# First recurrence of a two-sequence decoder: its jobs moved ahead of other work, its four terms added by TensorE

**Profile.** The page is one execution under the profiler, slowest core; times in us unless marked ns, Lnnn a source line. Parts: engine busy times, 40 slices in busy tenths (PEclk is TensorE's granted clock), DMA queues, the critical chain, the costliest instruction groups (busy, mean ns, idle before and its releaser), DMA issues. The chain is left out here.

```text
span 450.9 us, 7394 instructions
## 1 busy us (share of the span) xinstructions
PE 372.1 (83%) x2791; PEld 207.1 (46%) x2791; DVE 270.0 (60%) x577; ACT 210.0 (47%) x359; POOL 126.8 (28%) x119
## 2 busy tenths in 40 slices
PE   2777788798979989778798878676888898989986
PEld 1543333344445443324355543253544454755555
DVE  3765643666656471556644686548887658468345
ACT  2354556445536432225566352233454566345634
POOL 5000000145543052000000134011685564346600
PEclk9988999999999996889999998989998999999999
DMA  7600000010000000000001000000000000000000
GB/s 208 177 1 2 0 2 1 1 48 1 0 1 2 0 2 0 0 0 3 3 2 48 0 1 0 0 2 0 1 2 0 1 1 1 2 0 1 1 2 23
DMA packets 9688, 6.16 MB, mean 14 GB/s; under 512 B 3755, under 2 KB 8758, under 8 KB 9654
## 3 DMA queue, kind: packets, MB, share of 16 engines
q1 hardware_dynamic: 9654, 5.69, 4.8%
HBM read 5.39 MB, written 0.26 MB: 13 GB/s over the span
## 5 line engine op out<-in xcount | busy, mean ns | idle before, releaser
L1258 DVE TENSOR_REDUCE mxw<-PS 128x2 f32<-128x1024 f32 x48 | 58.5, 1221 | 24.2 <-PE PS L640 23.9
L1029 ACT ACTIVATE Pc<-PS 128x1024 f32<-128x1024 f32 x48 | 49.0, 1022 | 23.1 <-PE PS L668 21.9
L554 POOL TENSOR_TENSOR Psum<-Pc 128x512 f32<-128x512 f32 x24 | 30.9, 1289 | 101.9 <-ACT Pc L1029 101.3
L1255 DVE TENSOR_REDUCE mx<-PS 128x4 f32<-128x1024 f32 x32 | 39.0, 1223 | 27.0 <-PE PS L633 26.9
L696 PE MATMUL ACC<-Pc,V 128*64 128x256 f32 x384 | 52.2, 393 | 0.0
L556 POOL TENSOR_TENSOR Psum<-Psum,Pc 128x512 f32<-128x512 f32 x22 | 27.9, 1267 | 39.2 <-ACT Pc L1029 38.9
L1029 ACT ACTIVATE Ps<-PS 128x1024 f32<-128x1024 f32 x32 | 32.7, 1022 | 12.0 <-PE PS L652 11.0
L696 PEld LDWEIGHTS ACC<-Pc,V 128*64 128x64 f32 x384 | 23.5, 136 | 24.1 <-issue 15.8
L708 PE MATMUL PS<-ones_h 128*128 128x512 f16 x122 | 30.3, 395 | 2.1 <-DVE Khl_a L1307 2.0
L568 POOL TENSOR_TENSOR mid<-mid 128x256 f32<-128x256 f32 x2 | 1.4, 725 | 100.5 <-ACT mid L1134 100.5
L557 POOL TENSOR_TENSOR Psum<-Psum,Pc 128x512 f32<-128x512 f32 x22 | 28.0, 1272 | 1.7
(11 more groups left out here) (286 smaller groups left out, 716.0 us busy)
## 6 DMA issues: line engine op xcount, KB each, us to landing
Qm<-mrow SPq DMA_DIRECT2D x64, 0.5 KB, 1.7
wq_c<-in_c_Wq_dram SPq DMA_DIRECT2D x1, 512.0 KB, 5.3
spread<-in_c_Wo_dram SPq DMA_DIRECT2D x1, 512.0 KB
Pc<-in_ctx_dram SPq DMA_DIRECT2D x1, 384.0 KB, 4.5
wk_c<-in_c_Wk_dram SPq DMA_DIRECT2D x1, 384.0 KB, 6.5
wv_c<-in_c_Wv_dram SPq DMA_DIRECT2D x1, 384.0 KB, 7.4
csth<-in_const_dram SPq DMA_DIRECT2D x1, 320.0 KB, 4.9
x<-in_x_dram SPq DMA_DIRECT2D x2, 128.0 KB, 2.4
```

What stands on the lines that cost most here:

```text
L554: alone(v.tensor_tensor(t, p[:, :, 0, :], p[:, :, 1, :], ALU.add), "sums_done")
L1029: e = A(to, src.rearrange("p a c -> p (a c)"), ACT.Exp, scale=PHASES[name].scale)
L1255: last = v.tensor_reduce(to, src.rearrange("p e (t s) -> p e t s", t=2), AX, ALU.max)
L1258: last = v.tensor_reduce(to, src, AX, ALU.max)
```

**Timings so far.**

| | us |
|---|---|
| median of 3 runs (lowest, highest) | 452.13 (451.67, 454.27) |
| the profiled execution | 452.82 |
| its span from first to last instruction | 450.9 |
| TensorE busy, share | 372.1, 83% |
| VectorE busy, share | 270.0, 60% |
| ScalarE busy, share | 210.0, 47% |
| GpSimd busy, share | 126.8, 28% |
| mean granted TensorE clock (1 is 2.4 GHz, 0.5 is 1.2 GHz) | 0.966 |

**Task.**

```python
def step(state, inp):
    qt, kt, vt, bt = inp
    kk = kt[..., :, None] * kt[..., None, :]
    bb = bt[..., None, None]
    state = state * (1.0 - bb * kk) + bb * (vt[..., :, None] * kt[..., None, :])
    out_t = jnp.einsum('bhij,bhj->bhi', state, qt)
    return (state, out_t)
```

**Patch.**

- The plan. `dn` is cut in two jobs, `dn` and `dn2` (the part after ACT's root), and both stand ahead of `dg`. In `ends` the new order is: rv of sequence 1, sp0, V6, zT, sp1, out, V7, sp2, ln, sp3, K4 with its low half, oT, ln2, dl, xt, K5 (high), dl2, yT, dp of sequence 1, low half of K5, dout, ln4, K6 (high), ln24, xt4, dn of sequence 1, low half of K6, dn2 of sequence 1. K7 with its low half moves into part `three`, just before `dt` of sequence 1; `dp`, `dn`, `dn2` leave that part.
- The sum over j. For sequence 0 POOL only multiplies; each product goes to a place of its own (`d_terms`), and TensorE adds and transposes in one: 16 products of 128 x 128 with the identity into one bank, four after each `d_prod`. For sequence 1 POOL adds as before. ACT's wait for `d_added` goes, and ACT's `dp` of sequence 1 waits for `oT` instead of `dout`.
- `prep`: the 8 wide products first, then (mixer only) the waits for the classes and the 8 one-row products.
- The two memsets of V8 go from POOL to the start of VectorE.
- WARM: 18 products ahead of xt of sequence 1 go, 6 ahead of oT come, yT and xt4 have 8 instead of 12.

```diff
@@ schedule
-        15: [dp, rt_], 16: [dg, dn], 18: [dt]})
-    ends = [rv_] + [s0] + K1[4] + [zT_, s1] + V1[6] + [out_] + ln_ + [s2] + K1[5] + [s3] + ln2_ + V1[7] + xt_ + [oT, dl] + K1[6] \
-        + [dl2, yT] + K1[7] + [dout] + ln4 + ln24 + xt4
+        15: [dp, rt_], 16: [dn, dn2, dg], 18: [dt]})
+    ends = [rv_, s0] + V1[6] + [zT_, s1, out_] + V1[7] + [s2] + ln_ + [s3] + K1[4] + [oT] + ln2_ + [dl] + xt_ + K1[5][:1] \
+        + [dl2, yT, dp_] + K1[5][1:] + [dout] + ln4 + K1[6][:1] + ln24 + xt4 + [dn_] + K1[6][1:] + [dn2_]
-        -9: [dp], -8: [dg, dn], -5: [dt], -4: [s0], -2: [s1], 0: [s2], 2: [s3], 4: [oT], 5: [dl], 6: [dl2],
+        -8: [dg_], -5: K1[7] + [dt], -4: [s0], -2: [s1], 0: [s2], 2: [s3], 4: [oT], 5: [dl], 6: [dl2],
@@ WARM
-    job("rt", "mixer", 0): 6, job("dt", "", 0): 16, job("xt", "", 1, 3): 18, job("yT", "", 0): 12, job("xt", "", 0, 4): 12,
+    job("rt", "mixer", 0): 6, job("dt", "", 0): 16, job("oT"): 6, job("yT", "", 0): 8, job("xt", "", 0, 4): 8,
@@ decoder
-        d_acc = wq2["cross0"]
+        d_terms = [wq2["cross0"][:], d_kq, d_kbv, d_q[1]]
@@ gpsimd
-            alone(v.memset(V8, 0.0), "pool_set")
-            alone(v.memset(V8.rearrange("p t h c -> p (t h) c")[:, :, 8:9], 1.0), "v8_set")
-                        alone(v.tensor_tensor(d_acc[:], d_st, q_, ALU.mult), "d_prod")
-                    else:
-                        alone(v.tensor_tensor(q_, d_st, q_, ALU.mult), "d_prod")
-                        alone(v.tensor_tensor(d_acc[:], d_acc[:], q_, ALU.add), "d_added")
+                    alone(v.tensor_tensor(d_terms[u], d_st, q_, ALU.mult), "d_prod")
+                    if b == 1 and u > 0:
+                        alone(v.tensor_tensor(d_terms[0], d_terms[0], d_terms[u], ALU.add), "d_added")
@@ tensor, prep
-                            mm(to, w["h"][:, unit], hl16[:, b, 0, X * S:(X + 1) * S], start=True, stop=False)
-                            last = mm(to, w["l"][:, unit], hl16[:, b, 1, X * S:(X + 1) * S], start=False, stop=not classes)
-                            if classes:
+                            mm(to, w["h"][:, unit], hl16[:, b, 0, X * S:(X + 1) * S], start=(uu == 0), stop=False)
+                            last = mm(to, w["l"][:, unit], hl16[:, b, 1, X * S:(X + 1) * S], start=False, stop=not classes and uu == 1)
                     if classes:
                         pe.wait_ge(sem("cls_done"), 1)
                         pe.wait_ge(sem("csth_in"), 16)
@@ tensor, oT
+                    for m in range(4 if b == 0 else 0):
+                        pe.wait_ge(sem("d_prod"), m + 1)
+                        if m == 0:
+                            dst = take(j)
+                        for e in range(2):
+                            for t in range(2):
+                                last = mm(dst[:, 0, t * P:(t + 1) * P], d_terms[m][:, e * S + t * P:e * S + (t + 1) * P], ident,
+                                          start=(m == 0 and e == 0 and t == 0), stop=(m == 3 and e == 1 and t == 1))
@@ scalar
-                        after(act, "dout")
+                        after(act, "oT")
-                    if u >= 3:
-                        act.wait_ge(sem("d_added"), 3 * b + u - 2)
@@ vector
+            then(v.memset(V8, 0.0))
+            v.memset(V8.rearrange("p t h c -> p (t h) c")[:, :, 8:9], 1.0).then_inc(sem("v8_set"), 1)
+                elif kind == "dn2":
```

More of the change, by code:

```diff
@@ L152, in delta @@
 def delta(b):
-    return norm_jobs(3, b) + [job(k, "", b) for k in ("dp", "dg", "dn", "dt")] + \
+    return norm_jobs(3, b) + [job(k, "", b) for k in ("dp", "dg", "dn", "dn2", "dt")] + \
         [job("sp", "", b, m) for m in range(4)] + [job(k, "", b) for k in ("oT", "dl", "dl2", "yT", "dout")]
@@ L578, in _ @@
                     q_ = d_q[u % 2]
-                    if u == 0:
-                        if b == 1:
-                            after(pool, "oT")
-                        alone(v.tensor_tensor(d_acc[:], d_st, q_, ALU.mult), "d_prod")
-                    else:
-                        alone(v.tensor_tensor(q_, d_st, q_, ALU.mult), "d_prod")
-                        alone(v.tensor_tensor(d_acc[:], d_acc[:], q_, ALU.add), "d_added")
-                    if u == 3:
-                        alone(v.tensor_tensor(d_acc[:, 0:S], d_acc[:, 0:S], d_acc[:, S:2 * S], ALU.add), "d_sum")
+                    if u == 0 and b == 1:
+                        after(pool, "oT")
+                    alone(v.tensor_tensor(d_terms[u], d_st, q_, ALU.mult), "d_prod")
+                    if b == 1 and u > 0:
+                        alone(v.tensor_tensor(d_terms[0], d_terms[0], d_terms[u], ALU.add), "d_added")
+                    if b == 1 and u == 3:
+                        alone(v.tensor_tensor(d_terms[0][:, 0:S], d_terms[0][:, 0:S], d_terms[0][:, S:2 * S], ALU.add), "d_sum")
                 elif kind == "tern":
@@ L770, in _ @@
                     classes = name == "mixer"
+                    dst = take(j)
+                    for X, w in enumerate((spread_k, spread_q)):
+                        for uu in range(2):
+                            to, unit = dst[:, X, uu * S:(uu + 1) * S], slice((2 * u + uu) * P, (2 * u + uu + 1) * P)
+                            mm(to, w["h"][:, unit], hl16[:, b, 0, X * S:(X + 1) * S], start=(uu == 0), stop=False)
+                            last = mm(to, w["l"][:, unit], hl16[:, b, 1, X * S:(X + 1) * S], start=False, stop=not classes and uu == 1)
                     if classes:
@@ L773, in _ @@
                         pe.wait_ge(sem("csth_in"), 16)
[L774 to L777, removed]
-                            mm(to, w["h"][:, unit], hl16[:, b, 0, X * S:(X + 1) * S], start=True, stop=False)
-                            last = mm(to, w["l"][:, unit], hl16[:, b, 1, X * S:(X + 1) * S], start=False, stop=not classes)
-                            if classes:
+                        for X, rows in enumerate((cls_k, cls_q)):
+                            for uu in range(2):
                                 for c, r in enumerate((R_POS, R_NEG)):
-                                    last = mm(to, csth[0:1, r:r + P], rows[0:1, c, b, :], start=False, stop=(c == 1))
+                                    last = mm(dst[:, X, uu * S:(uu + 1) * S], csth[0:1, r:r + P], rows[0:1, c, b, :],
+                                              start=False, stop=(uu == 1 and c == 1))
                     last.then_inc(sem("ring"), 1)
@@ L926, in _ @@
                 elif kind == "oT":
-                    pe.wait_ge(sem("d_sum"), b + 1)
-                    dst = take(j)
-                    turn_tokens(dst[:, 0, :], lambda t: d_acc[:, t * P:(t + 1) * P]).then_inc(sem("ring"), 1)
+                    if b == 1:
+                        pe.wait_ge(sem("d_sum"), 1)
+                        dst = take(j)
+                        last = turn_tokens(dst[:, 0, :], lambda t: d_terms[0][:, t * P:(t + 1) * P])
+                    for m in range(4 if b == 0 else 0):
+                        pe.wait_ge(sem("d_prod"), m + 1)
+                        if m == 0:
+                            dst = take(j)
+                        for e in range(2):
+                            for t in range(2):
+                                last = mm(dst[:, 0, t * P:(t + 1) * P], d_terms[m][:, e * S + t * P:e * S + (t + 1) * P], ident,
+                                          start=(m == 0 and e == 0 and t == 0), stop=(m == 3 and e == 1 and t == 1))
+                    last.then_inc(sem("ring"), 1)
                 elif kind == "yT":
@@ L1401, in _ @@
                         .then_inc(sem("dve_side"), 1)
+                elif kind == "dn2":
+                    heads = lambda r: r.rearrange("p (a d) -> p a d", d=8)
+                    over = lambda r, n: r.unsqueeze(2).to_broadcast([P, n, 8])
                     dve.wait_ge(sem("d_root"), b + 1)
```

5 lines of the change are left out of this document (3 added, 2 removed).

**Estimate beforehand.** Bound in the middle stage by a chain: the first sequence's recurrence with norm, gate and projection. Start 1.1, prep 1.5 and 1.6, middle stage 9.85 sum to 14.05 us: 438.1 from the median of 452.1, range 433.5 to 444.5.

**Outcome.** Run time went down by 3.7%.

| | before | after | forecast |
|---|---|---|---|
| median of the runs (lowest, highest) | 452.49 (451.67, 454.27) | 436.48 (432.25, 437.89) | 438.1 (433.5 to 444.5) |
| ratio, 95% interval | | 0.9626 (0.9551 to 0.9701) | 0.969 |
| profiled execution, its span | 452.82, 450.9 | 432.25, 430.5 | |
| TensorE, VectorE, GpSimd busy | 372.1, 270.0, 126.8 | 358.3, 267.5, 120.7 | |
| mean granted clock, profiled execution | 0.966 | 0.988 | |

Four per cent faster, inside the range. The profiled execution of the kernel after is its fastest; the other three took 435.58 at a mean granted clock of 0.98, and 437.38 and 437.89 at 0.973. Taken again beside the experiments, the same kernel gave 434.26 (432.92 to 435.29, six runs). So the gain is 16.0 to 18.7 us by medians, and the pair of profiles, one of them the fastest execution, shows 20.4 of span.

A forecast was written before the change was run, and what follows sets the result against it.

The forecast's parts named there:

- The bound and its mark: Middle stage, 245 to 297 us: bound by a chain; behind the second sequence's transposes (304.45) later stages move whole.
- Start: VectorE's start: without POOL's memset, first normed tile near 6.1 instead of 7.24; gain 1.1 us, bounds 0.4 and 1.4.
- Prep: TensorE's four preps: wide products fill the wait for classes, 1.5 us; fewer weight switches in three later preps, 1.6 us.
- The third term: Behind the first prep: if filling the hole keeps the clock up, V and K give up to 3.3 us; not counted.
- first rival: The clock stays up where it fell, also after prep: up to 3.3 us more, 435 us; chance 0.12.
- Norm and transposes: First sequence's dn and dt: dn ahead of dg, transposes start at 252.0 when the products of ones end; 1.2 us gained.
- Rounds and sum: First sequence's scans and oT: last scan ends 270.8, total gain 2.9 us; oT's copy at 273.25, total 5.1 us.
- Tail: From dl2 to the second transposes: K6 goes behind, yT gains 8.6 us; transposes at 294.6 against 304.45, total 9.85.
- clock falls in oT: Rival: last four products, xt, K5, dp of sequence 1, dout and K6 at half speed; 5 us, so 443; chance 0.15.
- slower: Rival: TensorE enters the attention's stage at half the clock and doesn't recover; 455 us, chance 0.04.
- The rivals on the other side: No gain in the middle, 447.9 us, chance 0.07; attention stage at half clock, 455 us, chance 0.04.
- the earlier recurrence only makes VectorE wait elsewhere: Rival: second stage held by its own attention work, only start and prep gain; 447.9 us, chance 0.07.

The follow-up runs named there:

- the old order: Changed kernel with the list of jobs and products of ones as before; sum on TensorE, prep and start stay changed: 444.14 us, ratio 0.9815.
- the filled hole alone: Kernel before with 21 products of ones in front of the first prep instead of 14, nothing else: 448.79 us, ratio 0.9925.
- prep alone: Kernel before with only the new order of products in prep: 441.28 us, ratio 0.9792.
- The extended burst: 21 instead of 14 products of ones before the first prep: changed kernel with prep's old order 439.46 us, kernel before 448.79 us.
- the shorter burst: Changed kernel with 4 instead of 12 products of ones ahead of dt of sequence 1: 433.3 us, ratio 0.959.
- K7 later: Changed kernel with K7 and its low half one step later, behind dt of sequence 1: 435.35 us, ratio 0.9621.

**Why the prediction was right, and where it was not.**

**The bound and its mark: right.** The middle stage is a chain, and behind the second sequence's transposes the later stages moved whole: from there to the end it took 146.45 before and 145.2 to 145.5 in seven of the kernels tried, whatever was changed ahead (147.2 with the old order and 146.3 with the filled hole alone). The 1.2 not forecast is clock: 0.96 in the third stage of the earlier trace rows, 1.00 after, and prep alone, with the old order, shows 145.3 too.

**Start: 1.1 forecast, 1.5 in this pair.** The tile came at 5.76, and at 5.55 to 6.13 in the nine profiles with this start, so the forecast's 6.1 lies at their edge. It let POOL's next memset hold VectorE until 5.5. Up to prep it is worth 0.7 to 1.4 over all the profiles; the rest of this pair's 2.7 is clock between 24 and 27 us that the forecast didn't have.

**Prep: the mechanism right, the size wrong.** Forecast 3.1; measured 7.4 between the burst and dn with prep alone, 7.6 in this pair. The terms: first prep 1.5, measured 1.87. Three later ones 1.6, measured 2.3 to 2.8, of which 3 times 0.61 are the switches, as read from the earlier trace rows. The third term, V and K at full clock, 3.3, stood in the text but was priced as a rival with 0.12. The extended burst shows it at 3.2 and 3.35 in the traces. So forecast and first rival held together, and the step that failed is this term, left out of the sum at a chance of 0.12: the earlier trace rows had shown both the hole of 1.66 and the half clock right behind it, and the forecast itself let the hole shrink to 0.7. Taken as likeliest, the sum would have been 17.35, and the time 434.8.

**Norm and transposes: 1.2 forecast, 1.34 measured**, and for the reason given: the burst of 16 ended at 241.77, the tokens were ready at 241.29.

**Rounds and sum.** Counted from the dt transposes, the end of the last scan was forecast at 18.8 and came at 18.9; oT's copy 21.3, came 21.6. These steps were right to 0.3.

**Tail.** yT forecast at 25.3; 26.8 in the profiled execution, 25.6 in the repeated one. That is the rival *clock falls in oT*, in the one and not in the other, at 1.5 us and not 5: it hit K5 and the burst behind it, and the granted clock was back at 1.00 from 275 us. It was mis-sized because it let the fall last up to K6; within the burst of eight in front of yT (2.11, where 1.89 is the full-clock time) it was back. Second transposes forecast at 42.6, came at 43.6 and 43.8; without the one fall of the clock that each execution had (K5 in the one, the burst of twelve in the other) both would be at about 42.5. So the order of work in the tail was forecast to 0.2, and the 1.0 is clock.

**Range and total.** The measured 436.48 stands 1.6 below the forecast and 434.26 for the same kernel 3.8 below, near the lower end. In the pair of profiles the shift is 20.4 where 14.05 was forecast, a miss of 6.35: ahead of prep 1.55, first prep 0.4, the clock behind it 3.2, the later preps 0.9, norm 0.15, behind the second transposes 1.15, and the tail 1.0 the other way. That the first median came within 1.6 of the forecast is partly luck: two of its four executions had a mean clock of 0.973 and took 437.4 and 437.9, the profiled one 0.988, and in which stages the slower ones lost it no trace shows. The sum left out clock both ways, gained behind prep and lost elsewhere. The last lines of the forecast give *slower* 0.03 where its own list gave 0.04; nothing hangs on it.

**The rivals on the other side fell.** The attention stage ran at 1.00. That the earlier recurrence only makes VectorE wait elsewhere is wrong for the change. One step on, both kernels that brought the second transposes 2.2 and 4.0 earlier gained nothing that can be measured, but not because VectorE is busy for 26.1 of 30.6 us behind them: with the shorter burst the advance of 1.6 us came through that stage whole and was lost to the clock behind it, and with K7 later it was lost at once, to the same wait in a new place and the clock behind that.

**The rule on the clock.** In the kernel before, the clock was at half behind the hole of 1.66 (V 3.78) and behind the wait for POOL's sum (K6 3.31); with prep alone it stayed at full behind the same wait of 2.1 (K6 1.88). The runs show that the same hole in the same program does it in one execution and not in the next (K5 3.40 and 1.88). The Trainium skill (TensorE: Matmul & The Clock Gate, the section on HAM oscillation) has waits of about 3 to 5 us between bursts put the clock back, every time; all holes here but the one of 6.93 us are shorter, 1.66 to 2.54 us, and the traces agree that it can happen, not that it always does.

**What to carry to other kernels.**

Where a hole on TensorE is followed in the trace by products at half speed, price the two together and take the clock as the likeliest case: here a hole cut from 1.66 to 0.64 us gave 1.9 us at once and over 3 us of clock. Work that needs no late input belongs in front of the wait and not behind it, and if there is none, products of ones will do. A stage in which one engine is full still moves whole when it starts earlier: 1.6 us went through such a stage unchanged. Where an advance disappears, look for the operation at which it ends before blaming the full engine; here it was a wait that had only moved, or the clock behind a hole.

**What was unexpected of the hardware.**

- VectorE's memset of 2048 f32 per partition took 1.76 us, as good as POOL's 1.80. The Trainium skill (VectorE: DVE Perf Modes, the section on zero memsets) gives one element per cycle, from which the estimate was 2.1; the measurement decides, 0.86 ns per element.
- What POOL's memset holds up depends on when an input lands: the two-element step (1.69 and 1.44), or, where the constants landed 0.48 us later, the normed tile (1.54 instead of 0.60).
- The time of one kernel follows its mean granted clock from execution to execution: before, 449.94 at 0.973 and 455.7 at 0.959; after, 432.25 at 0.988 and 437.38 at 0.973. Prep alone gave 10.7 by medians where its own stretch shows 7.4, with four runs from 440.12 to 445.49. Whether the clock in a later stage was up because of prep or by chance is open: three of its four runs had 0.988 or more, none of the 35 of the kernel before had more than 0.973.
